# Local attention scores: one 64-wide product for two query blocks, behind the narrow ones

**Trace summary.** One profiled execution on the slowest core, in us unless ns is written; L12 is line 12 of the kernel. 1 busy time (PEld: TensorE's weight loads), 2 busy tenths in 40 slices (PEclk: granted clock), 3 DMA queues, 4 the chain that ended last, 5 costly groups with the idle time before them and its releaser, 6 DMA issues.

```text
span 2527.6 us, 98078 instructions
## 1 busy us (share of the span) xinstructions
PE 2404.8 (95%) x36442; PEld 1704.9 (67%) x36442; DVE 1996.7 (79%) x4388; ACT 1885.3 (75%) x6630; POOL 1765.9 (70%) x1605
## 2 busy tenths in 40 slices
PE   7999888879999999999999999999999999899999
PEld 6888555546666666667666666666667666477874
DVE  5555699978888888888888888888888888655644
ACT  4777899868888888888888888888888888533323
POOL 2888887488888888888888888888888888222200
PEclk9999999999999999999999999999999999899999
DMA  4000200021112111211112111211111111100000
GB/s 123 15 15 16 51 14 14 10 85 36 33 33 67 38 36 33 59 42 42 33 41 59 42 33 34 64 41 37 33 54 47 42 33 34 33 1 1 1 1 17
DMA packets 177876, 91.06 MB, mean 36 GB/s; under 512 B 40974, under 2 KB 174328, under 8 KB 177408
## 3 DMA queue, kind: packets, MB, share of 16 engines
q1 hardware_dynamic: 168574, 80.42, 11.8%
q0 software_dynamic: 8192, 4.21, 1.2%
q10 hardware_dynamic: 642, 0.15, 0.0%
HBM read 30.57 MB, written 3.76 MB: 14 GB/s over the span
## 4 chain that ended last, share of the span: by engine, by line
PE 82%; DVE 9%; issue 5%; POOL 2%; ACT 1%; SPq 0%; DMA 0%; DVEq 0%; POOLq 0%; ACTq 0%
PE bank L1197 13%; PE bank L1214 9%; PE scores L1249 7%; PE bank L1260 7%; PE bank L1204 6%; PE scores L1231 6%; PE bank L1186 3%; PE bank L1292 3%; PE bank L1310 2%; PE bank L639 2%; PE bank L1301 2%; PE scores L1225 2%; DVE rg_prod L1011 2%; PE scores L671 2%; PE bank L1934 1%
## 5 line engine op out<-in xcount | busy, mean ns | idle before, releaser
L1636 POOL TENSOR_TENSOR rs<-ssc,neg_half 128x8 f32<-128x8 f32 x384 | 643.6, 1676 | 39.0 <-DVE ssc L1456 39.0
L1564 ACT ACTIVATE pr<-scores,negmax 128x64 f32<-128x64 f32 x1536 | 461.6, 313 | 48.3 <-DVE negmax L1464 23.5
L1626 POOL TENSOR_TENSOR t_pair<-qn_pair,tabs 128x512 f32<-128x512 f32 x384 | 488.8, 1273 | 12.2 <-DVE qn_pair L1444 11.6
L1616 POOL TENSOR_TENSOR pr<-pr,rec 128x256 f32<-128x256 f32 x384 | 235.2, 613 | 282.6 <-DVE rec L1436 282.6
L1197 PE MATMUL bank<-wqk,xs 128*128 128x512 f32 x768 | 402.6, 606 | 12.4 <-DVE qn_pair L1444 11.3
L1564 ACT ACTIVATION_READ_ACCUMULATOR pr<-scores,negmax 128x1 f32 x1536 | 311.4, 203 | 0.0
L1083 POOL DMA_INDIRECT rg_win<-rg_images,share_down x256 | 256.7, 1003 | 70.3 <-issue 55.2
L1452 DVE TENSOR_REDUCE ss<-sq 128x8 f32<-128x512 f32 x384 | 261.0, 680 | 33.9 <-ACT sq L1587 32.9
L1444 DVE TENSOR_TENSOR qn_pair<-bank,rs 128x512 f32<-128x512 f32 x384 | 257.4, 670 | 26.8 <-POOL rs L1636 26.6
L1555 ACT COPY vt<-bank 128x256 f32<-128x256 f32 x361 | 135.2, 374 | 186.6 <-issue 186.3
L1214 PE MATMUL bank<-oT,wo 128*128 128x128 f32 x1536 | 266.2, 296 | 0.0
(11 more groups left out here) (313 smaller groups left out, 5499.6 us busy)
## 6 DMA issues: line engine op xcount, KB each, us to landing
rg_prod<-vt SPq DMA_DIRECT2D x1536, 32.0 KB, 1.9
wqk<-in_L_ffn_Wqkv SPq DMA_DIRECT2D x20, 256.0 KB, 2.9
rg_win<-rg_images,share_down POOLq DMA_INDIRECT x256
wv<-in_L_ffn_Wqkv SPq DMA_DIRECT2D x20, 128.0 KB, 2.3
wo<-in_L_ffn_Wo SPq DMA_DIRECT2D x20, 128.0 KB
w<-in_L_ffn_W SPq DMA_DIRECT2D x6, 341.0 KB
rg_images<-rg_prod SPq DMA_DIRECT2D x1, 1625.0 KB, 8.3
ZT<-in_x SPq DMA_DIRECT2D x4, 256.0 KB, 4.0
```

The costliest lines, as they stand in the source:

```text
L1564: ex = act.activation(pr[t % 2][:, h * BAND:(h + 1) * BAND], sl_ps[:, h // 2, h % 2 * BAND:(h % 2 + 1) * BAND], ACT.Exp, bias=negmax[t % 2 ...
L1626: pool.tensor_tensor(t2[t % 2][:, :].rearrange("p (i h f e) -> p i h f e", i=2, h=GH, f=2), qn[t % 2][:, :].rearrange("p (i h f e) -> p i ...
L1636: pool.tensor_tensor(rs[t % 2][:, :], ssc[t % 2][:, :], neg_half[:, 0:8], ALU.pow)\
```

**Old kernel.**

| what | us |
| --- | --- |
| median of 3 runs (lowest to highest) | 2528.93 (2528.82 to 2530.35) |
| the profiled execution's own time | 2529.43 |
| its span | 2527.6 |
| PE busy | 2404.8 (95% of the span) |
| DVE busy | 1996.7 (79%) |
| ACT busy | 1885.3 (75%) |
| POOL busy | 1765.9 (70%) |

**Computes.**

```python
def local_attention(q, k, v):
    nw = n // w                                   # w = WINDOW = 32
    bq, bk, bv = (t.reshape(b, h, nw, w, d) for t in (q, k, v))
    def look(t):
        p = jnp.pad(t, ((0, 0), (0, 0), (1, 0), (0, 0), (0, 0)))
        return jnp.concatenate([p[:, :, :nw], p[:, :, 1:]], axis=3)
    bk2, bv2 = look(bk), look(bv)
    ...
    mask = (it < jb) | (it > jb + w) | (jb == -1)
    sim = jnp.einsum('bhwie,bhwje->bhwij', bq, bk2) * QK_SCALE
    sim = jnp.where(mask, -jnp.finfo(sim.dtype).max, sim)
    attn = jax.nn.softmax(sim, -1)
    return jnp.einsum('bhwij,bhwje->bhwie', attn, bv2)
...
for i in range(DEPTH):                            # DEPTH = 6
    x = attn_layer(shift_tokens(x), ...) + x
    x = ffn_layer(shift_tokens(x), ...) + x
```

**Change tried.**

`BLOCKS` becomes two groups. The first holds the query blocks at 64 and at 96, 32 queries each; the second holds the queries 0 to 63 as one block against the keys 0 to 63. All narrow products of both pairs come first, then the wide ones. The stationary operand of a wide product has 64 columns in place of 32. A tick has 12 score products in place of 16.

```diff
-BLOCKS = ((0, 0), (0, WINDOW), (WINDOW, 2 * WINDOW), (2 * WINDOW, 3 * WINDOW))
+BLOCKS = (((WINDOW, BAND, BAND + WINDOW), (BAND, BAND + WINDOW, P)), ((0, 0, BAND),))
...
-                for pair in range(2):
-                    for key, lo in BLOCKS:
-                        for r in range(2):
-                            row = slice(r * HD, (r + 1) * HD)
-                            mm = pe.matmul(sl_ps[lo:lo + WINDOW, r, pair * BAND:(pair + 1) * BAND],
-                                           st[row, pair * P + lo:pair * P + lo + WINDOW],
-                                           st[row, (2 + pair) * P + key:(2 + pair) * P + key + BAND],
-                                           start=False, stop=True, skip_group_check=True)
+                for blocks in BLOCKS:
+                    for pair in range(2):
+                        for key, lo, hi in blocks:
+                            for r in range(2):
+                                row = slice(r * HD, (r + 1) * HD)
+                                mm = pe.matmul(sl_ps[lo:hi, r, pair * BAND:(pair + 1) * BAND],
+                                               st[row, pair * P + lo:pair * P + hi],
+                                               st[row, (2 + pair) * P + key:(2 + pair) * P + key + BAND],
+                                               start=False, stop=True, skip_group_check=True)
                 mm.then_inc(a.sc_ready, 1)
```

**Forecast.** The prediction took TensorE to bound the local layers' stage; four more records in series, less possible overlap, summed to 0.1 to 0.35 us a slot, likeliest 0.2, times 384 77 us, so 2606 us, range 2545 to 2665 us.

**Effect.** New time over old: 1.0243, so slower.

The change makes the kernel slower: 2593.18 us (median of 8 runs, 2591.55 to 2595.09) against 2531.23 us for the kernel before (median of 8 runs, 2528.82 to 2534.14). The ratio is 1.0243, with a 95% interval of 1.0232 to 1.0255: 62 us more. The profiled execution took 2595.95 us, a little more than any of these runs; its span is 2594.1 us. Its mean granted clock is 0.99, as before, and 1.00 (the 2.4 GHz level) from the first score record to the last in both kernels, so the clock has no part in the difference.

The account below looks back on a forecast made before the run.

Parts of the forecast that it names:

- TensorE bounds the local stage and each slot pays in full: Local layers: the chain of waits in a 4.43 us slot names only matmuls, so score products' cost is paid in full.
- dropping four of sixteen products saves nothing: Score products: 8 of 32 records go, but products overlap, so the 0.10 us a slot of proportional shares isn't saved.
- The strongest rival in the prediction: Array limited by issuing records: eight saved at 12 ns give back 0.10 us a slot, ending at 2492 us; faster 0.12.
- four more steps come in series: Wide score products: four records deep on two more parts, behind the narrow ones; four in series are 0.21 us.
- the prediction's upper bound: Wide products: steps of one part 0.10 us apart, as in the attention where a load comes between, would make 0.40 us.
- The likeliest forecast: Sum for a slot: likeliest 0.2 us more, out of 0.1 to 0.35 us; times 384 that is 77 us.
- The 54 ns themselves: One record's step on a part: it streams 64 columns, and 512 columns take 0.43 us, so 54 ns.
- the wide products might start before the second narrow pair ends: Score products: wide ones use other columns than the second narrow pair, so may start before it ends; no separate size.
- this gap moves ahead of the wide ones and isn't added: Between scores and attention: the gap of about 0.15 us where the form changes only moves ahead of the wide products.
- the multiplication by 384: Whole kernel: the likeliest 0.2 us a slot, times 384 slots, is 77 us more.
- The range: Whole kernel's time: 2545 to 2665 us around the predicted 2606 us.
- its own lower bound of 0.1 us a slot: Low end of the summed extra cost of a slot, 0.1 to 0.35 us.

**Why the prediction was right, and where its sum was off.**

The cause of the 62 us: the wide products put four more records in series on two of the parts of TensorE's array, and the attention products that follow need those same parts. A part is the piece of the array that one product takes, and the size of the piece is the product's form: 64 rows by 32 columns for a narrow score product, 64 by 64 for a wide one and for an attention product. Each product is two records. Records on different parts start 7 ns apart, records on the same part one step of about 58 ns apart. The wide products stand behind the narrow ones because 0.146 us pass, from the last start to the first, where the form changes. The kernel before has that gap too, ahead of the attention, so the gap is moved and not added. The matmuls are the chain of the slot, so the slot pays.

Counted in steps on the deepest part, the kernels line up (chain of waits, scores and attention of one slot):

| kernel | steps and gaps from the scores to the end of the attention | us a slot | time, us |
| --- | --- | --- | --- |
| before | 4 narrow, gap, 6 attention | 0.87 | 2531.23 |
| the change | 4 narrow, gap, 4 wide, 6 attention | 1.05 | 2593.18 |
| the wide product split back | 4 narrow, gap, 6 attention | 0.89 | 2539.12 |
| wide products on four parts (sums land on the wrong queries) | 4 narrow, gap, 2 wide, 6 attention | 0.96 | 2558.45 |
| wide products first | 4 wide, gap, 4 narrow, gap, 6 attention | 1.22 | 2650.57 |
| all products wide (some queries miss keys) | 4 wide, 6 attention | 0.72 | 2498.30 |

The prediction, step by step:

- That TensorE bounds the local stage and each slot pays in full held almost. Scores and attention grew from 0.871 to 1.063 us a slot (means over the slots, from the first score record to the first of what follows them). The forecast was 0.2 us, the trace shows 0.19.
- That dropping four of sixteen products saves nothing held nearly. The narrow ones are eight instead of sixteen, and first start to last start still takes 212 ns instead of 238: they lie on four parts instead of eight, four records deep as before. The strongest rival in the prediction was that each record costs 12 ns to issue, so that eight fewer save 0.10 us a slot; the narrow phase gave back 0.03 us of that, and the kernel became slower.
- That four more steps come in series held. In one slot they are 0.106, 0.060, 0.057 and 0.058 us, the last one up to the attention record on the same part: not 0.10 us throughout, as the prediction's upper bound had it. The first wide record on a part starts together with its own weight load and lasts 267 ns; the later ones last 218, and their loads start 52 to 57 ns ahead of them. The kernel before has such a first step of 0.106 us too, at the head of its attention. With the change the wide products pay it, and from the first attention record behind them on their parts to the last of all it takes 0.271 us, where the attention took 0.332 from first to last. So the sum of one slot is 0.28 for the four steps, less 0.06 for the attention and 0.03 for the narrow products: 0.19 us. The likeliest forecast, four times 54 ns with nothing given back, came to 0.21 us, and that it lay so close is in part luck.
- The 54 ns themselves, a record's 64 columns at the rate of 512 columns in 0.43 us, came near the 56 to 58 ns of a step, but that the columns set the step isn't shown. In the kernel before, attention records of 32 columns with an equally wide weight load also start 59 and 58 ns apart on one part (1212.462, 1212.521, 1212.579), and once 30 ns (1212.432 to 1212.462). That speaks for the weight load at least there; no run separates the two.
- That the wide products might start before the second narrow pair ends did not come true as a saving: no wide record starts beside the narrow ones, though its part is free. They start 0.146 us after the last narrow record's start, 1245.706 to 1245.852. The Trainium skill, on the page "TensorEngine Tiling (Array Packing)", section "Key Properties", says that a change of the tiling mode drains the engine; the trace agrees in so far as 0.146 us pass from last to first start here and the same again between the narrow scores and the attention of the kernel before (1212.121 to 1212.267), against 7 ns between different parts within one form. By its modelled end the last narrow record still ran until 1245.922, so the trace doesn't show the array empty. With the wide products put first, which makes three such changes between mask and attention out of two, the kernel took 2650.57 us, 57 us more than with the change, or 0.15 us a slot.
- That this gap moves ahead of the wide ones and isn't added held: attention follows wide products without one.
- The term that was mis-sized is the multiplication by 384: 0.19 us times 384 is 74 us, and the kernel grew by 62. The profiled executions show where the rest went. From the first score record to the last TensorE was busy 69.5 us longer (1611.1 to 1680.6), its idle time fell by 7.7 us, and the stretch grew by 61.8 us (1649.2 to 1711.0). The last 4 or 5 us between 74 and 69.5 aren't located, and another 5 us by which the spans differ lie outside this stretch, where nothing was changed. Slots that were not bound by TensorE took the addition out of a wait. Of sixteen slots one, in which the feed-forward's Gelu runs, lasts about 5.5 us, and its mean went only from 5.474 to 5.482 us; at most of the other positions the slot grew by 0.18 to 0.20 us, at four of them by 0.06 to 0.15.
- The range began at 2545 us, below the 2567 us that its own lower bound of 0.1 us a slot gives; the measured time needed no such room.

The timeline's mask products, L1225, show such a long slot, before:

```profile
1266.27 0.28 PE L1225 MATMUL scores<-local_mask,ident 128*128 128x128 bf16 x2
...
1271.96 0.27 PE L1225 MATMUL scores<-local_mask,ident 128*128 128x128 bf16 x2 [1.10 <-issue]
```

and after:

```profile
1297.58 0.28 PE L1225 MATMUL scores<-local_mask,ident 128*128 128x128 bf16 x2
...
1303.12 0.27 PE L1225 MATMUL scores<-local_mask,ident 128*128 128x128 bf16 x2 [0.76 <-issue]
```

The idle time ahead of the mask, in brackets, shrinks from 1.10 to 0.76 us while the slot doesn't grow. What ends that wait is ScalarE: the kernel lets the mask wait for the exponentials of the tick before, and before the change the last of these ran from 1271.65 to 1271.86, 0.10 us ahead of the mask, behind the Gelu and two table loads of 1.28 us each.

What told the causes apart: with the order kept and the wide product split into two narrow ones again the kernel took 2539.12 us, so the order costs 7 us and the width on few parts behind a form change the other 54. With the second pair's wide products on the other two parts it took 2558.45 us, 35 us less than the change with the same records: two of the four steps. With all score products wide, in the attention's own form and on four parts, it took 2498.30 us, 34 us less than before: neither a wide product nor its weight load is dear by itself.

VectorE gets the scores later, and no row shows that this costs time. Its waits for TensorE ahead of its maximum, over the stretch from 650 to 2000 us (us in total, times, longest us), before:

```profile
DVE negmax L1464 <- PE scores L1249: 85.0, 188, 0.9
```

and after:

```profile
DVE negmax L1465 <- PE scores L1250: 143.3, 254, 1.2
```

It waits longer, but the chain of waits over a slot of either kernel still holds matmuls alone.

**What to carry to other kernels.**

In these kernels small products cost by how many records stand in series on the same part of the array, plus a gap of about 0.15 us for each change of form, and not by how many there are. Before merging two into a wider one, count the depth on each part and the changes of form, up to the next product in the stream. Here merging half of the products left the narrow ones as deep as before and put the wide ones behind them. The kernel with only wide scores suggests that merging can pay when all products take the form of their neighbours, so that a gap falls away: it took 2498 us. But it leaves the keys 32 to 63 out for the queries 64 to 95, and no run shows what adding them would cost.

**What was not expected of the hardware.**

- Matmul records on different parts of the array start out of program order: the first attention record, issued behind the wide ones, started at 1246.030 while two wide records started at 1246.075 and 1246.082. The Trainium skill's page "TensorE: Matmul & The Clock Gate", in "Part 3: Packing small matmuls", says that matmuls start and end strictly in program order; the starts here differ from that, and the measurement decides. The semaphore behind them still came last: in the kernel before, the one that the attention's last record raises comes 44 ns after that record's modelled end (median of 384). With the change two attention records issued ahead of it start about 56 ns behind it, and the semaphore comes 113 ns after its end, 58 ns after theirs. So a wait for the last-issued record covered those that it had overtaken.
- The gap between forms is nearly the same for every pair that these kernels have, from last start to first start (medians): 0.146 us from narrow scores to wide scores or to the attention, 0.148 us from wide to narrow, 0.149 us from the mask's last record, of 128 rows and columns, to the first narrow or wide one, and 0.149 us from the attention to the projection.
- Records of different parts start 6 to 7 ns apart, so a round over eight parts takes about 54 ns and fits just into the 56 ns step of one part. With four parts, as in the narrow half of the change, the step is 55 to 57 ns too (1245.574, 1245.631, 1245.686): there no record starts in half of that time.
